# Hi and lo parts in the down product of a fused attention and FFN kernel, with gapped scale rows and two buffers y

### Which function is being tuned?

```python
def fp4_quant_dequant(x):            # BLOCK = 16, along the last dim
    xb = x.reshape(shape[:-1] + (shape[-1] // BLOCK, BLOCK))
    scale = jnp.max(jnp.abs(xb), axis=-1, keepdims=True) / 6.0
    scale = jnp.maximum(scale, jnp.float32(1e-12))
    xn = xb / scale
    idx = jnp.searchsorted(_MID, jnp.abs(xn))
    return (_GRID[idx] * jnp.sign(xn) * scale).reshape(shape)

def fp4_linear(x, w):
    return jnp.einsum('bsk,nk->bsn', fp4_quant_dequant(x), fp4_quant_dequant(w))

gate = fp4_linear(x, w_gate)         # x: 4 x 1024 x 256, w_gate, w_up: 704 x 256
y = fp4_linear(x, w_up)
h = jax.nn.silu(gate) * y
return fp4_linear(h, w_down)         # w_down: 256 x 704

# whole: xn = layernorm(x); x + attention(xn) + ffn(xn)
```

### Which lines change?

The scales of h are kept as 11 rows of 4 with a fifth, unused place at the end of each, in place of 44 in a run. `y`, the scaled h, has two buffers. `hT` holds a hi and a lo part in fp32r: ACT writes the hi part from PSUM as before, and DVE writes the lo part (PSUM value less hi part), between two of its rounding steps of a later tile. `wdT` is split once, into `wd_hl`. The down product becomes 18 fp32r matmuls where there were 6 in fp32. The turning of h waits for the lo part of the tile before, since both parts are read from `turn`. DVE's wait for POOL's last step of the tile before goes from ahead of the scaling to ahead of nothing (one tile further back), and a wait for POOL's first step stands ahead of the masking.

```diff
 def scale_steps(v, src, tmp):
-    amax, scale, inv, raw = (tmp[k][:, 0:nb] for k in (0, 1, 2, 5))
+    amax, inv, raw = (tmp[k][:, 0:nb] for k in (0, 2, 5))
+    scale = tmp[1] if len(tmp[1].shape) == 3 else tmp[1][:, 0:nb]
...
-    scales = sb("h_scales", [P, 2, FF // BLOCK16], F32)
+    amax, inv, m = (sb(f"f_{name}", [P, FF // n], F32) for name, n in (("amax", BLOCK16), ("inv", BLOCK16), ("m", 1)))
+    y = [sb(f"f_y{i}", [P, FF], F32) for i in range(2)]
+    scales = sb("h_scales", [P, 2, FF // BLOCK16 // GRP, GRP + 1], F32)
...
-    hT = sb("hT", [P, FT, P], F32)
+    hT = sb("hT", [P, 2, FT, P], F32R)
+    wd_hl = sb("wd_hl", [P, 2, FT * D], F32R)
...
-        return tmp[0], scales[:, t % 2, :], *tmp[2:], tmp[2]
+        return amax, scales[:, t % 2, :, 0:GRP], inv, y[t % 2], m, inv
...
+        def low_h(n):
+            dve.wait_ge(h_high, n + 1)
+            to, src = h_parts()
+            nc.vector.tensor_tensor(to[:, LO], src, to[:, HI].bitcast(F32), ALU.subtract).then_inc(h_low, 1)
...
+                if n >= 2:
+                    dve.wait_ge(hq_ready, n - 1)
                 block_scales(nc, chain, h[:, :], h_tmp(t), later)
-                if not (type(n) is int and n == 0):
-                    dve.wait_ge(hq_ready, n)
                 scaled, masked, bounded, summed, _, _ = round_steps(nc.vector, nc.vector, h[:, :], hq[:, 0:FF], h_tmp(t))
-                for step in (scaled, masked, bounded):
+                chain.link(scaled(), (lambda: low_h(n - 2)) if n >= 2 else None)
+                if n:
+                    dve.wait_ge(h_rounded, n)
+                for step in (masked, bounded):
                     chain.link(step())
...
         groups(dve, group)
+        low_h(TILES - 2)
+        low_h(TILES - 1)
...
+        pool.wait_ge(wd_high, 1)
+        nc.gpsimd.tensor_tensor(wd_hl[:, LO, :], wdT[:, :], wd_hl[:, HI, :].bitcast(F32), ALU.subtract).then_inc(wd_low, 1)
         groups(pool, group)
...
+        nc.scalar.activation(wd_hl[:, HI, :], wdT[:, :], ACT.Copy).then_inc(wd_high, 1)
         silu(0)
...
         def turn_h(n):
             pe.wait_ge(hq_ready, n + 1)
+            if not (type(n) is int and n == 0):
+                pe.wait_ge(h_low, n)
...
         def down(n):
-            pe.wait_ge(h_high, n + 1)
+            pe.wait_ge(h_low, n + 1)
...
             for j in range(FT):
-                ins = nc.tensor.matmul(down_ps[:, 0:D], hT[:, j, :], wdT[:, j * D:(j + 1) * D], start=j == 0, stop=j == FT - 1)
+                for hs, ws in PARTS:
+                    ins = nc.tensor.matmul(down_ps[:, 0:D], hT[:, hs, j, :], wd_hl[:, ws, j * D:(j + 1) * D],
+                                           start=k == 0, stop=k == 3 * FT - 1)
+                    k += 1
```

More of the change, by code:

```diff
@@ L99, in spread @@
 def spread(ap):
-    return ap.unsqueeze(2).to_broadcast([P, ap.shape[1], BLOCK16])
+    n = len(ap.shape)
+    return ap.unsqueeze(n).to_broadcast([*ap.shape, BLOCK16])
 def scale_steps(v, src, tmp):
     nb = src.shape[1] // BLOCK16
-    amax, scale, inv, raw = (tmp[k][:, 0:nb] for k in (0, 1, 2, 5))
+    amax, inv, raw = (tmp[k][:, 0:nb] for k in (0, 2, 5))
+    scale = tmp[1] if len(tmp[1].shape) == 3 else tmp[1][:, 0:nb]
     return [
@@ L127, in round_steps @@
     cols = src.shape[1]
-    scale, inv = (a[:, 0:cols // BLOCK16] for a in tmp[1:3])
+    inv = tmp[2][:, 0:cols // BLOCK16]
+    scale = tmp[1] if len(tmp[1].shape) == 3 else tmp[1][:, 0:cols // BLOCK16]
     y, m = (a[:, 0:cols] for a in tmp[3:5])
@@ L521, in ffn_part @@
     NG = TILES // GRP
-    tmp = tuple(sb(f"f_{name}", [P, GRP * D // n], F32)
-                for name, n in (("amax", BLOCK16), ("scale", BLOCK16), ("inv", BLOCK16), ("y", 1), ("m", 1)))
-    scales = sb("h_scales", [P, 2, FF // BLOCK16], F32)
+    amax, inv, m = (sb(f"f_{name}", [P, FF // n], F32) for name, n in (("amax", BLOCK16), ("inv", BLOCK16), ("m", 1)))
+    y = [sb(f"f_y{i}", [P, FF], F32) for i in range(2)]
+    scales = sb("h_scales", [P, 2, FF // BLOCK16 // GRP, GRP + 1], F32)
     wp_in = sb("wp_in", [P, 2, DC * WP], F32)
@@ L540, in ffn_part @@
     wp_high, wp_low, wo_high = sem("wp_high"), sem("wp_low"), sem("wo_high")
+    wd_high, wd_low, h_low = sem("wd_high"), sem("wd_low"), sem("h_low")
     h_summed, h_rounded, pad_zero = sem("h_summed"), sem("h_rounded"), sem("pad_zero")
@@ L560, in h_tmp, with h_parts @@
     def h_tmp(t):
-        return tmp[0], scales[:, t % 2, :], *tmp[2:], tmp[2]
+        return amax, scales[:, t % 2, :, 0:GRP], inv, y[t % 2], m, inv
+    def h_parts():
+        return hT, turn[:, 0:FPAD].rearrange("p (c n) -> p c n", c=FT)
     def x_parts(t):
@@ L673, in high_h @@
                 act.wait_ge(down_done, n)
-            nc.scalar.activation(hT[:, :, :], turn[:, 0:FPAD].rearrange("p (c n) -> p c n", c=FT),
-                                 ACT.Copy).then_inc(h_high, 1)
+            to, src = h_parts()
+            nc.scalar.activation(to[:, HI], src, ACT.Copy).then_inc(h_high, 1)
         def silu(n):
@@ L745, in down @@
         def down(n):
-            pe.wait_ge(h_high, n + 1)
+            pe.wait_ge(h_low, n + 1)
             if not (type(n) is int and n == 0):
                 pe.wait_ge(res_ready, n)
+            else:
+                pe.wait_ge(wd_low, 1)
+            k = 0
             for j in range(FT):
-                ins = nc.tensor.matmul(down_ps[:, 0:D], hT[:, j, :], wdT[:, j * D:(j + 1) * D], start=j == 0, stop=j == FT - 1)
+                for hs, ws in PARTS:
+                    ins = nc.tensor.matmul(down_ps[:, 0:D], hT[:, hs, j, :], wd_hl[:, ws, j * D:(j + 1) * D],
+                                           start=k == 0, stop=k == 3 * FT - 1)
+                    k += 1
             ins.then_inc(down_done, 1)
```

### What does the profiler show before the change?

How to read it: one execution, slowest core, us unless ns; L and a number is a source line. 1 busy time by engine, 2 the same in 40 slices (tenths; PEclk the granted TensorE clock), 3 DMA queues, 4 the chain that set the end, 5 groups by cost and what they waited for, 6 DMA issues and landing times.

```text
span 1834.4 us, 29198 instructions
## 1 busy us (share of the span) xinstructions
PE 1759.2 (96%) x10596; PEld 1088.1 (59%) x10596; DVE 1447.7 (79%) x2034; ACT 1066.0 (58%) x1334; POOL 1394.4 (76%) x688
## 2 busy tenths in 40 slices
PE   6979999968999999999999999999999999999899
PEld 4768999944555555555555555555555555554499
DVE  7978999978878887888788778888787878786263
ACT  4643333315666766676666666666666666767541
POOL 3863544414899899999998989999989899999810
PEclk9999999988999999999999999999999999999899
DMA  8651131121223253333234332233343323322594
GB/s 288 242 199 46 63 116 35 50 72 46 73 79 96 80 151 82 85 91 86 86 90 131 97 90 85 88 85 91 103 117 81 106 79 85 91 82 67 162 322 138
DMA packets 164591, 195.11 MB, mean 106 GB/s; under 512 B 48352, under 2 KB 112736, under 8 KB 164192
## 3 DMA queue, kind: packets, MB, share of 16 engines
q1 hardware_dynamic: 164448, 193.25, 33.9%
HBM read 133.69 MB, written 59.51 MB: 105 GB/s over the span
## 4 chain that ended last, share of the span: by engine, by line
PE 67%; DVE 19%; issue 4%; POOL 1%; DMA 1%; ACT 0%; SPq 0%; DVEq 0%; POOLq 0%; ACTq 0%
PE banks L1025 19%; PE banks L1003 17%; PE banks L945 11%; PE banks L979 9%; PE banks L1578 5%; PE banks L1008 3%; DVE half_max L1069 3%; PE banks L1034 2%; DVE h_scales L110 2%; DVE f_y L131 2%; DVE f_amax L109 2%; DVE f_y L134 2%; DVE h L583 1%; DVE q_lo L1112 1%; DVE f_inv L111 1%
## 5 line engine op out<-in xcount | busy, mean ns | idle before, releaser
L1190 POOL TENSOR_TENSOR acc<-acc,prob 128x1024 f32<-128x1024 f32 x384 | 917.8, 2390 | 80.4 <-ACT prob L1229 48.1
L1069 DVE TENSOR_REDUCE half_max<-banks 128x2 f32<-128x1024 f32 x512 | 627.1, 1226 | 218.3 <-PE banks L979 215.4
L1229 ACT ACTIVATE prob<-banks 128x1024 f32<-128x1024 f32 x512 | 509.6, 1023 | 398.4 <-PE banks L1008 390.5
L1025 PE MATMUL banks<-prob,v 128*64 128x512 f32 x2048 | 497.1, 606 | 0.0
L1241 ACT ACTIVATE banks<-max_all 128x1024 f32<-128x1024 f32 x256 | 263.4, 1029 | 15.3 <-DVE half_max L1069 3.4
L1025 PEld LDWEIGHTS banks<-prob,v 128*64 128x64 f32 x2048 | 124.6, 136 | 228.6 <-issue 190.2
L979 PE MATMUL banks<-k_hi,q_hi 64*128 64x512 f32 x1024 | 232.9, 451 | 17.9 <-DVE half_max L1069 16.3
L979 PEld LDWEIGHTS banks<-k_hi,q_hi 64*128 64x128 f32 x1024 | 96.5, 186 | 233.6 <-issue 125.9
L1190 POOL TENSOR_TENSOR acc<-prob,prob 128x1024 f32<-128x1024 f32 x64 | 153.5, 2399 | 92.7 <-ACT prob L1229 92.7
L945 PE MATMUL banks<-xT,wqk 128*128 128x512 f32 x768 | 217.3, 419 | 2.1 <-DVE k_lo L1112 2.1
L1003 PE MATMUL banks<-q_hi,k_hi 64*128 64x512 f32 x1024 | 204.4, 394 | 9.1 <-ACT prob L1229 9.1
(11 more groups left out here) (121 smaller groups left out, 2145.9 us busy)
## 6 DMA issues: line engine op xcount, KB each, us to landing
max_all<-max_scratch SPq DMA_DIRECT2D x64, 512.0 KB, 4.4
v_scratch<-v_out SPq DMA_DIRECT2D x32, 512.0 KB, 2.6
wqk<-wp_scratch SPq DMA_DIRECT2D x32, 512.0 KB, 3.8
v<-v_scratch SPq DMA_DIRECT2D x32, 512.0 KB, 5.8
inv_rows<-inv_scratch SPq DMA_DIRECT2D x128, 128.0 KB, 3.3
o_scratch<-o_norm SPq DMA_DIRECT2D x64, 256.0 KB, 2.2
o_in<-o_scratch SPq DMA_DIRECT2D x8, 2048.0 KB, 10.4
xn_scratch<-p_xT SPq DMA_DIRECT2D x32, 256.0 KB, 2.9
```

The lines of the kernel that those rows point to most:

```text
L1025: ins = nc.tensor.matmul(o_ps[head * DH:(head + 1) * DH, :], v[s % 2][:, kt, at:at + DH], prob[n % SLOTS][:, head, :], start=kt == 0, stop ...
L1069: nc.vector.tensor_reduce(half_max[:, half % 2, :, t % GRP, part], guess_bank(s, i), axis=AX.X, op=ALU.max, negate=True).then_inc(half_max ...
L1190: nc.gpsimd.tensor_tensor(acc[b][:, :, :], first, prob[n % SLOTS][:, :, :], ALU.add).then_inc(added, 1)
L1229: nc.scalar.activation(prob[n % SLOTS][:, :, :], s_ps[n % 2][:, :, :], ACT.Exp).then_inc(exp_done, 1)
```

### How fast was the old version?

| what | value |
|---|---|
| median of three runs | 1833.71 us (1833.51 to 1835.2) |
| profiled execution, its own time | 1836.2 us |
| span in its profile | 1834.4 us |
| PE busy | 1759.2 us (96%) |
| DVE busy | 1447.7 us (79%) |
| ACT busy | 1066.0 us (58%) |
| POOL busy | 1394.4 us (76%) |
| PE busy, 300 to 350 us (FFN) | 50.00 of 50.00 us |
| DVE busy, 300 to 350 us (FFN) | 48.11 of 50.00 us |
| mean granted TensorE clock, whole span | 0.986 |

### Faster or slower?

New time over old: 0.9963, so close to no change.

The changed kernel took 1828.25 us (median of 6 runs, 1827.12 to 1828.78) beside 1834.45 us for the kernel before on the same chip: a ratio of 0.9963, 95% interval 0.9951 to 0.9975, or 6.2 us. The span of the profiled execution went from 1834.4 to 1826.1 us, 8.3 us.

What follows compares the result with a forecast made beforehand. Two almost equal loops, PE 7.31 us and DVE 7.3 us, set the FFN tile, DVE deciding afterwards. Tiles -4 us, wo's split -1, stage end +2: -3 to -4 us, so 1830.0 us, range 1821 to 1839.

Steps and rivals of the forecast that it cites:

- Two loops of about equal length before: FFN tile before the change: PE takes 7.31 us without idle time, DVE's chain 7.3 us in the mean.
- PE would need 6.8 to 6.9 us afterwards: PE in the FFN tile: down product 2.2 us in place of 2.8, so about 6.8 us needed.
- has slack: PE in the FFN tile after the change: needs about 6.8 us and has time to spare, so DVE decides.
- The gap unblocks the scale step, and the wait moves to the scaling: DVE in the FFN tile: gapped rows remove POOL's block of about 1.1 us; the scaling then waits for POOL's end.
- A plain tile stays near 7.05 us: DVE's loop behind POOL's end: loses 0.7 us, gains an estimated 0.8 us for the lo part, stays near 7.05 us.
- A pair tile pays 0.5 us extra where it paid 1.0: Each fourth FFN tile: POOL's weight pair split runs beside the lo part, costing 0.5 us extra in place of 1.0.
- the way to the other side: Slower case: the pair split gets ahead of the waiting scaling, over 1.2 us per pair tile; attention 4 us late: 1838 us.
- Two tiles with wo's split give 1 us: The two FFN tiles with wo's split: -1 us from both.
- The end costs 2 us: End of the FFN: attention's first DVE work stands behind the last lo part, +2 us.
- The split of wdT hides ahead of the first tile: Ahead of the first FFN tile: the split of wdT is hidden there.

### Why the prediction came out right, and which of its steps did not

The main cause of the measured 6.2 us is the gap in the scale rows. With it alone the kernel took 1829.3 us for 1835.5 (ratio 0.9968, interval 0.9957 to 0.9978), as much as the whole change gives (0.9963, 0.9951 to 0.9975); with all of the change but the gap it took 1862.3 us. The gap ends a block: DVE's step that writes the 44 scales fell from 1.28 to 0.20 us beside the same POOL instruction, and the step that reads them fell from 1.21 to 0.20 us in the tiles where POOL also splits a weight pair (pair tiles below, the others plain). The three-pass down product, the lo parts of h that DVE makes for it and the second buffer y shorten the tiles by about as much again (first to last h 227.9 us before, 221.4 with the gap alone, 215.5 with everything), and give that back at the end of the FFN (from the last h to attention's first `half_max` 26.7, 26.3, 31.7 us).

The time forecast was 1830.0 us, range 1821 to 1839, and 1828.25 was measured. That closeness is partly luck: two terms of the sum missed in opposite directions. The tiles gave 12.4 us where 5 had been forecast, and the end of the FFN cost 5.0 us where 2 had.

- **Two loops of about equal length before, PE's 7.31 us and DVE's 7.3 us in the mean: held.** With DVE relieved by the gap alone, PE's down products still started 7.30 to 7.32 us apart, and of the 25 intervals ahead of the loop's end only the five that DVE had lengthened shrank. The chain of waits ran through DVE, and the 1.28 us of its scale step looked like a gain in nearly every tile; for PE, 20 of those 25 intervals were as long without the block as with it.
- **PE would need 6.8 to 6.9 us afterwards: held.** Its steps add up to 6.86 us without a wait, and its down products now start 6.87 us apart in plain tiles. That it "has slack" was wrong by the next point: DVE's loop came down to the same length.
- **The gap unblocks the scale step, and the wait moves to the scaling: held.** 0.20 us, and a scaling of 1.05 us that ends 0.74 us after POOL's step. The Trainium skill, page "VectorE: DVE Perf Modes", section "What auto-detection actually checks", says that a single-source instruction between SBUF operands takes its two-port mode when the outermost dimensions of source and destination are both even or equal; here they were 44 and 44, and are 44 and 11. The Trainium skill's page "SBUF — State Buffer", section "Who interferes with whom", adds that two-port instructions contend with GpSimd, and those with two SBUF inputs do beside a GpSimd instruction that reads SBUF, while the other DVE instructions do not. The traces agree with both: 1.28 to 0.20 us for the scale step, and for the scaling, with its two SBUF inputs, 0.89 us alone, 1.05 us when issued beside POOL's last step, and 1.89 us behind a pair split in the kernel with one buffer y.
- **A plain tile stays near 7.05 us: this step failed; it took 6.86.** The prediction said that behind POOL's end the loop loses 0.7 us, the second scale step and the reciprocal, and gains 0.8 us, the lo part. From the 7.04 us before, these two terms give 7.14 us, not the 7.05 written down. Both were about right (0.76 and 0.87 us measured). What was missing is a third term: the scaling cost 0.93 us behind POOL's end before and was counted as unchanged, but it now stands issued 0.3 us ahead of that end, and the lo part could start 0.67 us after it. With one buffer y, where a semaphore holds the scaling, it started 0.92 us after, and the plain tile took 7.11 us: that is the tile that the prediction had in mind.
- **A pair tile pays 0.5 us extra where it paid 1.0: the mechanism held, its size was off; it pays 0.24.** Before, the 1.0 us was the second scale step, blocked by the split (1.21 us for 0.19); the gapped rows release this step too (0.20 us). The prediction had read the split's block from the last pair tile, where the scaling took 1.47 us; in an ordinary one the scaling took its 0.89 us. With 7.10 us for 8.05, seven of the eight pair tiles gave 6.6 us, more than half of the tiles' 12.4; the eighth, the loop's last interval, gave 0.27 us. The scaling, already waiting, goes ahead of POOL's split, the split runs beside the lo part, and only the masking meets its rest. With one y the order turns round and the pair tile takes 8.12 us. So the way to the other side that the prediction named, the split getting ahead of the scaling, is real, and the second buffer is what prevents it: without it the kernel took 1844.5 us.
- **Two tiles with wo's split give 1 us: under-sized.** They gave 1.8 us (9.13 to 8.23 and 9.13 to 8.25 us).
- **The end costs 2 us, because attention's first DVE work stands behind the last lo part: wrong in size and in cause.** PE has no gate and up product left there, and sat idle 3.99 us for a lo part which DVE's order put behind the last tile's block maximum, scale steps and scaling; then it was granted 0.50 of its clock (1.2 GHz), and a down product took 4.21 us for 2.42. With that one lo part moved ahead, the wait was 1.89 us, the product took 2.42 us, and 3.0 us came back. From the start of the last down product to attention's first `half_max` the changed kernel took 14.3 us, the kernel before 14.7: attention's DVE work came no later than before, and the whole loss, 5.4 us, lay ahead of that product, in PE's waits for lo parts and the low clock. With the lo part moved ahead, 0.9 us of it were left there, and the low clock fell on the last product instead (3.92 us for 2.42).
- **The split of wdT hides ahead of the first tile: held, as far as the traces tell.** The first h started 0.9 us later than before, but 1.3 us later in the kernel with the gap alone, which has no such split, and 0.0 us later in the kernel with the one lo part moved ahead, which has it.

What stays open: attention and output ran 1.8 us shorter after the change, and 1.2 to 2.9 us shorter in the experiments, with the same instructions. No run was made for it. It may be no effect of the change at all: one execution of each kernel was profiled, that of the kernel before was some 1.8 us above its own median, and its executions spread over 3.6 us (1832.9 to 1836.5).

### What carries over to other kernels?

- Where two engines' loops are equally long, take the spacing of each engine's own repeated instruction over many tiles as its need, and price a gain on one of them only down to the other's spacing; the rest of that gain counts once the other loop gets shorter too.
- A short instruction that lasts as long as another engine's step beside it can be blocked rather than busy: compare it with the same instruction where the other engine is idle (here 1.28 us and 0.18). Its shape may release it, but then ask which next instruction meets the same block, and whether it stands issued (here 0.67 us to the next instruction) or behind a semaphore (0.92 us, or 1.9 and more where another instruction got ahead of it).
- Work placed beside a step in the steady loop, as the lo part here, keeps that place in the last rounds, where nothing else covers it: look at the last tiles by themselves.

### What did the runs show of the hardware that was not expected?

- A blocked DVE instruction is not simply shifted by its wait. The scaling takes 0.89 us alone; issued 0.3 us ahead of POOL's end it was over 0.74 us after that end (and 0.74 to 0.75 us after it also when issued 0.6 us ahead, in the last tiles), and the next DVE instruction started 0.25 us earlier, counted from POOL's end, than with a scaling that a semaphore released.
- Between a DVE instruction that waits for POOL and POOL's own next one, DVE's went first: the pair split took 1.94 us for 1.29 while the scaling that had been waiting ran. The other way round, with one buffer y, the scaling took 1.89 us for 0.89 when the split had started 0.15 us ahead of it.
- In the 3.99 us that TensorE waited for a lo part its granted clock fell to 0.50 (1.2 GHz), and it stayed there from 365 to 370 us; with a wait of 1.89 us at the same place it kept 1.00. The length of one wait doesn't settle it: of the later waits of 1.89 us, the one in the changed kernel left the clock at 1.00, and the one in the kernel with the lo part moved ahead was followed by 0.50 from 372 to 375 us.
